# More store stages and count buffers in a four-layer graph kernel, with matrices loaded later and ScalarE's queue reordered

**Profile.** How to read it: one execution, slowest core, us unless ns; L and a number is a source line. 1 busy time by engine, 2 the same in 40 slices (tenths; PEclk the granted TensorE clock), 3 DMA queues, 4 the chain that set the end, 5 groups by cost and what they waited for, 6 DMA issues and landing times.

```text
span 854.3 us, 9938 instructions
## 1 busy us (share of the span) xinstructions
PE 670.0 (78%) x3456; PEld 284.2 (33%) x3456; DVE 613.2 (72%) x1268; ACT 337.6 (40%) x380; POOL 148.2 (17%) x130
## 2 busy tenths in 40 slices
PE   5697858866959777786779977777369999999681
PEld 5233323323324333343334442332242232333230
DVE  0779999634668576584654568789668888888867
ACT  1000000124557343344443366776035555556352
POOL 0000000000000000000000000000008888787650
PEclk9988988987979888988989998999779999999995
DMA  9999940597633974713459997310000745574001
GB/s 329 426 426 425 427 172 4 199 398 286 231 117 132 421 278 155 277 44 126 164 225 429 421 426 313 137 54 1 5 1 1 308 191 204 256 320 161 0 1 42
DMA packets 32864, 182.29 MB, mean 213 GB/s; under 512 B 4395, under 2 KB 18667, under 8 KB 21099
## 3 DMA queue, kind: packets, MB, share of 16 engines
q1 hardware_dynamic: 16684, 170.12, 48.7%
q10 hardware_dynamic: 16128, 11.51, 4.1%
HBM read 169.26 MB, written 12.35 MB: 213 GB/s over the span
## 4 chain that ended last, share of the span: by engine, by line
PE 40%; DVE 32%; DMA 11%; ACT 7%; issue 6%; ACTq 1%; POOL 1%; DVEq 0%; POOLq 0%; SPq 0%
PE banks L608 12%; DMA codes<-work 10%; DVE banks L1248 9%; PE banks L773 8%; ACT work L924 5%; PE banks L815 4%; DVE slots L1342 4%; PE banks L816 3%; DVE work L1298 3%; PE banks L730 2%; PE banks L737 2%; DVE slots L1607 1%; PE banks L591 1%; ACTq L927 1%; DVE stats L1198 1%
## 5 line engine op out<-in xcount | busy, mean ns | idle before, releaser
L608 PE MATMUL banks<-slots,work 128*64 128x384 f32 (+1 forms) x1664 | 334.9, 558 | 15.4 <-issue 9.3
L579 POOL TENSOR_TENSOR slots<-slots 128x512 f32<-128x512 f32 (+1 forms) x126 | 148.0, 1204 | 680.7 <-DVE slots L1607 680.3
L608 PEld LDWEIGHTS banks<-slots,work 128*64 128x64 f32 x1664 | 124.5, 149 | 195.0 <-issue 183.7
L1298 DVE SCALAR_TENSOR_TENSOR work<-slots,work 128x384 uint8<-128x384 f32 (+1 forms) x205 | 121.0, 590 | 77.9 <-ACT work L924 69.1
L924 ACT ACTIVATE work<-work,cols 128x768 uint8<-128x768 uint8 (+1 forms) x104 | 102.6, 987 | 104.9 <-DMA codes<-work 60.7
L1047 ACT ACTIVATE slots<-banks,cols 128x1024 f32<-128x1024 f32 (+1 forms) x91 | 95.6, 1053 | 88.5 <-PE banks L816 71.7
L1248 DVE SCALAR_TENSOR_TENSOR banks<-slots,banks 128x768 f32<-128x768 f32 (+1 forms) x96 | 98.6, 1027 | 3.1
L773 PE MATMUL banks<-slots,work 128*64 128x512 f32 (+1 forms) x364 | 93.1, 592 | 1.4 <-POOL slots L579 1.4
L906 ACT COPY work<-banks 128x384 f32<-128x384 f32 (+1 forms) x32 | 16.2, 506 | 153.2 <-PE banks L608 147.3
L1607 DVE SCALAR_TENSOR_TENSOR slots<-slots,banks 128x1024 f32<-128x1024 f32 (+1 forms) x63 | 71.3, 1139 | 6.3 <-ACT slots L1047 5.5
L962 ACT ACTIVATE slots<-slots,cols 128x1152 uint16<-128x1152 uint8 x54 | 64.8, 1247 | 27.5 <-PE banks L737 27.5
(11 more groups left out here) (181 smaller groups left out, 513.8 us busy)
## 6 DMA issues: line engine op xcount, KB each, us to landing
slots<-a_blocks SPq DMA_DIRECT2D x73, 1664.0 KB, 17.3
slots<-a_blocks SPq DMA_DIRECT2D x4, 6656.0 KB, 19.1
codes<-work ACTq DMA_DIRECT2D x78, 96.0 KB, 2.0
slots<-codes SPq DMA_DIRECT2D x6, 672.0 KB, 12.9
slots<-codes SPq DMA_DIRECT2D x6, 624.0 KB, 10.4
codes<-work ACTq DMA_DIRECT2D x26, 128.0 KB, 1.7
slots<-a_blocks SPq DMA_DIRECT2D x1, 3328.0 KB, 12.1
slots<-codes SPq DMA_DIRECT2D x2, 896.0 KB, 12.5
```

The lines of the kernel that those rows point to most:

```text
L579: pool.tensor_tensor(s, s, a6(t % 2, 2 * h + u, cnt), ALU.mult).then_inc(mul_p, 1)
L608: last = pe.matmul(banks[side * D:(side + 1) * D, c % 2, 0:cnt * P], operand[:, order[at], :], a_slot[:, s0:s0 + cnt, order[at], :], start ...
L1298: dve.scalar_tensor_tensor(split(counts[pair % 2][:, u * w:(u + 1) * w], cnt), a_slot[:, s0:s0 + cnt, NB - 1 - (2 * i + u), :], 0.0, split ...
```

**Old kernel.**

| | before |
|---|---|
| device time, median of 3 | 855.59 us |
| the profiled execution's own time | 856.15 us |
| its span in the trace | 854.3 us |
| PE / VectorE / ScalarE / GpSimd busy | 670.0 / 613.2 / 337.6 / 148.2 us |
| chain that ended last, by engine | PE 40%, DVE 32%, DMA 11%, ACT 7%, issue 6% |
| busy of 320 us from 180 to 500 us: PE / DVE / ACT | 255.6 / 189.8 / 136.0 us |
| mean HBM rate over the span | 213 GB/s |

**Task.**

```python
# layer 0: Chebyshev, adj @ three times
T_curr = adj @ x;  out = x @ W[0] + T_curr @ W[1]
for k in (2, 3):
    T_next = 2 * (adj @ T_curr) - T_prev
    out += T_next @ W[k];  T_prev, T_curr = T_curr, T_next
# layer 1: one more product and a small MLP
u = tanh(concat([X, t]) @ W1 + b1) @ W2 + b2
u += adj @ (X @ B.T) - adj.sum(1) * (X @ B.T)
# layer 2: weights by rank of the non-zeros of a row
mask = adj != 0
rank = cumsum(mask, axis=1); deg = rank[:, -1:]; k = minimum(deg, 100)
pos = rank - (deg - k)
out = (mask * where(pos > 0, 0.5 ** (k - pos), 0)) @ (x @ weight) + bias
# layer 3: pairwise logarithmic maps on a ball, weighted by adj / deg
```

**Modification.**

- Six store stages in the place of four: three in the region they had, three in the space of `cst`, the SBUF tile of the constant matrices. Pairs from product 23 on use the first three alone.
- `cst` is loaded after the stores of its three stages have landed; two preparations on it (`btp`, `lw2`) move from the beginning to VectorE's product 23. Three columns that are wanted early come in a small tile `few_sb`.
- Three count buffers in the place of two, four row-sum buffers in the place of one. `counts_after` runs two products after its counts in the place of one, in step 6 in the place of 10; `base_codes` and the stores of the bases move back by one product as well. All 13 count steps of a chunk follow the turn of the previous product, and of chunk 7 nine of them follow the turn of the last product of the pass.
- In products 24 to 31 ScalarE does its own copies first, then all stores of the product.
- Two pairs move from products 25 and 26 to products 22 and 23 (`PAIRS_IN`).

```diff
-STAGES = 4
+LATE_STAGES, STAGES = 3, 6
-PAIRS_IN = {9: 6, 10: 7, ..., 21: 8, 22: 5, 23: 4, 24: 4, 25: 4, 26: 4}
+PAIRS_IN = {9: 6, 10: 7, ..., 21: 8, 22: 6, 23: 5, 24: 4, 25: 3, 26: 3}
+LATE_PAIRS = sum(count for at, count in PAIRS_IN.items() if at < 23)
...
-        counts = [words(late_codes + 256 * n, 256).bitcast(U8) for n in range(2)]
-        stage = [words(at, 256).bitcast(U8) for at in (late_codes + 512, own + 576, own + 832, own + 1088)]
-        row_sums = words(own + 1088, 256).bitcast(BF16)
+        counts = [words(late_codes + 256 * n, 256).bitcast(U8) for n in range(3)]
+        stage = [words(own + 576 + 256 * n, 256).bitcast(U8) for n in range(LATE_STAGES)] + \
+                [cst[:, 256 * n:256 * (n + 1)].bitcast(U8) for n in range(STAGES - LATE_STAGES)]
+        row_sums = [words(at, 256).bitcast(BF16) for at in (late_codes, late_codes + 256, late_codes + 512, own + 1088)]
+        def stage_of(pair):
+            return pair % STAGES if pair < LATE_PAIRS else (pair - LATE_PAIRS) % LATE_STAGES
+        def stored_from(n, pairs):
+            return 16 * sum(stage_of(pair) == n for pair in range(pairs))
...
# SyncE
-                    sp.dma_start(cst[:, :], consts).then_inc(c_ld, 16)
+                    sp.dma_start(few_sb[:, :], few).then_inc(c_ld, 16)
...
+            for n in range(LATE_STAGES, STAGES):
+                sp.wait_ge(st_done[n], stored_from(n, LATE_PAIRS))
+            sp.dma_start(cst[:, :], consts).then_inc(k_ld, 16)
...
# TensorE, first pass and the beginning of the second
-                        between[10] = lambda n=n: counts_after(n - 1)
+                    if n >= 2:
+                        between[6] = lambda n=n: counts_after(n - 2)
...
-                        if n == 2 * NC + 1:
-                            between[6] = lambda: counts_after(2 * NC - 1)
+                        if n < 2 * NC + 2:
+                            between[6] = lambda n=n: counts_after(n - 2)
...
# ScalarE, products 0 to 23
-                if 2 <= n <= JOBS:
-                    store_base(n - 2)
+                if 3 <= n <= JOBS + 1:
+                    store_base(n - 3)
...
# ScalarE, products 24 to 31
-                store_codes(n, slice(0, 4 if m == 0 else 2))
                 if m == 2 * NC - 1:
                     for u in range(3):
                         decode(u)
                 turned4(m, c)
                 tanh4(m, c)
-                if m:
-                    store_codes(n, slice(2, 4))
                 to_sbuf(n, c, CHUNKS[c])
-                store_codes(n, slice(4, None))
+                store_codes(n, slice(None))
...
# VectorE, count_codes
-                        if at == 0:
-                            dve.wait_ge(b8_st, 16 * (JOBS - 1))
-                    if pair >= 2:
-                        dve.wait_ge(cv, pair - 1)
+                    if pair in (1, 2):
+                        dve.wait_ge(b8_st[NC + pair], 16)
+                    if pair >= 3:
+                        dve.wait_ge(cv, pair - 2)
...
# VectorE, the loop of products
-                if n < 2 * NC:
-                    count_rows(n, range(0, 3))
+                if n == 0:
+                    count_rows(0, range(PAIRS))
+                    fold_rows(0)
                 count_codes(n, slice(0, 2))
                 if n:
                     (back_1, back_2, back_3)[(n - 1) // (2 * NC)]((n - 1) % (2 * NC))
-                if n < 2 * NC:
-                    count_rows(n, range(3, PAIRS))
-                if 1 <= n < 2 * NC:
-                    base_codes(n - 1)
-                if n < 2 * NC:
+                if 1 <= n < 2 * NC - 1:
+                    count_rows(n, range(PAIRS))
                     fold_rows(n)
-                if n == 2 * NC + 1:
-                    base_codes(2 * NC - 1)
+                if n == 2 * NC - 1:
+                    count_rows(n, range(0, 4))
+                if n == 2 * NC:
+                    count_rows(n - 1, range(4, PAIRS))
+                    fold_rows(n - 1)
+                if 2 <= n < 2 * NC + 2:
+                    base_codes(n - 2)
                 count_codes(n, slice(2, None))
+                if n == 6 * NC - 1:
+                    dve.wait_ge(k_ld, 16)
+                    chain(dve.tensor_tensor(const("btp")[:, 0:D], const("btp")[:, 0:D], bt63, ALU.subtract))
+                    chain(dve.tensor_scalar(const("lw2"), const("lw2"), UNSCALE, None, ALU.mult))
+                    dve.sem_inc(k_rdy, 1)
```

More of the change, by code:

```diff
@@ L69 @@
 FIRST_CODES = 14
-STAGES = 4
+LATE_STAGES, STAGES = 3, 6
 WEIGHT_RING = 6
 JOB_ORDER = [6, 7, 0, 1, 2, 3, 4, 5]
-PAIRS_IN = {9: 6, 10: 7, 11: 7, 12: 7, 13: 9, 14: 6, 15: 6, 16: 5, 17: 7, 18: 5, 19: 5, 20: 5, 21: 8, 22: 5, 23: 4, 24: 4, 25: 4, 26: 4}
+PAIRS_IN = {9: 6, 10: 7, 11: 7, 12: 7, 13: 9, 14: 6, 15: 6, 16: 5, 17: 7, 18: 5, 19: 5, 20: 5, 21: 8, 22: 6, 23: 5, 24: 4, 25: 3, 26: 3}
+LATE_PAIRS = sum(count for at, count in PAIRS_IN.items() if at < 23)
 ROW_STEPS = PAIRS + 2
@@ L95 @@
 for _name, _w in (("ident", P), ("btp", D + 1), ("btd", 2 * D), ("w1e", P), ("w1o", P), ("w2", D), ("lw2", D),
-                  ("b2", D), ("lb2", D), ("tcol", 1), ("w1t", 1), ("b1", 1), ("valid", 1), ("unfold", D + 1)):
+                  ("b2", D), ("lb2", D), ("valid", 1), ("unfold", D + 1)):
     COLS[_name] = (_at, _at + _w)
@@ L146, with gnn_kernel @@
 ROOT_PARTS = bf16_parts(struct.unpack("<f", struct.pack("<f", ROOT))[0])
-def gnn_kernel(nc, a_blocks, xt, x_nat, wx, early, consts, late, tri, out):
+def gnn_kernel(nc, a_blocks, xt, x_nat, wx, early, consts, few, late, tri, out):
     with ExitStack() as ctx:
@@ L160, in gnn_kernel @@
         cst = sb("cst", [P, NCONST])
+        few_sb = sb("few_sb", [P, 3])
         tri_sb = sb("tri_sb", [P, 2, P], BF16)
@@ L226, in split_of @@
             return words(spl_at[first] + (j - first) * SPL_W, cnt * SPL_W).bitcast(BF16).rearrange("p (j c) -> p j c", c=3 * D)
-        counts = [words(late_codes + 256 * n, 256).bitcast(U8) for n in range(2)]
-        stage = [words(at, 256).bitcast(U8) for at in (late_codes + 512, own + 576, own + 832, own + 1088)]
-        row_sums = words(own + 1088, 256).bitcast(BF16)
+        counts = [words(late_codes + 256 * n, 256).bitcast(U8) for n in range(3)]
+        stage = [words(own + 576 + 256 * n, 256).bitcast(U8) for n in range(LATE_STAGES)] + \
+                [cst[:, 256 * n:256 * (n + 1)].bitcast(U8) for n in range(STAGES - LATE_STAGES)]
+        row_sums = [words(at, 256).bitcast(BF16) for at in (late_codes, late_codes + 256, late_codes + 512, own + 1088)]
+        assert 256 * (STAGES - LATE_STAGES) <= NCONST
+        def stage_of(pair):
+            return pair % STAGES if pair < LATE_PAIRS else (pair - LATE_PAIRS) % LATE_STAGES
+        def stored_from(n, pairs):
+            return 16 * sum(stage_of(pair) == n for pair in range(pairs))
         assert 896 + 768 <= REGION
@@ L239, in base_of @@
                 return wide_base[:, :] if c == WIDE else words(own + 1344 + 96 * NARROW.index(c), 96).bitcast(U8)
-            return (late_base[:, :], counts[1][:, 0:4 * P], counts[0][:, 0:3 * P], late_base[:, :])[c]
+            return (late_base[:, :], counts[1][:, 0:4 * P], counts[2][:, 0:3 * P], late_base[:, :])[c]
         assert 1344 + 3 * 96 <= REGION
@@ L335, in gnn_kernel @@
         b8 = sem("base_codes_ready")
-        b8_st = sem("base_codes_stored")
-        b8_last = sem("last_base_codes_stored")
+        b8_st = [sem(f"base_codes_stored{n}") for n in range(JOBS)]
+        k_ld = sem("matrices_loaded")
+        k_rdy = sem("matrices_ready")
         b8_ld = [sem(f"base_codes_loaded{c}") for c in range(NC)]
@@ L432, in _ @@
                 load_rows(c, 1)
-            sp.wait_ge(b8_st, 16 * (JOBS - 1))
-            sp.wait_ge(b8_last, 16)
+            sp.wait_ge(b8_st[NC], 16)
+            sp.wait_ge(b8_st[NC + 1], 16)
             for c in range(NC):
@@ L460, in _ @@
             for n in range(STAGES):
-                sp.wait_ge(st_done[n], 16 * len(range(n, JOBS * PAIRS, STAGES)))
+                sp.wait_ge(st_done[n], stored_from(n, JOBS * PAIRS))
+            for n in range(JOBS):
+                sp.wait_ge(b8_st[n], 16)
             load_codes(0, 0)
@@ L635, in counts_after @@
                 w = CHUNKS[c][1] * P
-                pe.matmul(banks[:, 6 + n % 2, 0:w], tri_sb[:, 0, :], row_sums[:, 0:w], start=True, stop=True)\
+                pe.matmul(banks[:, 6 + n % 2, 0:w], tri_sb[:, 0, :], row_sums[n % 4][:, 0:w], start=True, stop=True)\
                     .then_inc(after, 1)
@@ L667, in turn4 @@
                 k, (s0, cnt) = m // NC, CHUNKS[c]
+                if m == 0:
+                    pe.wait_ge(k_rdy, 1)
                 pe.wait_ge(xf_rdy, (1 - k) * NC + (c + 1))
@@ L912, in store_base @@
                 act.wait_ge(b8, n + 1)
-                act.dma_start(codes[n][:, 0:CHUNKS[n % NC][1] * P], base_of(n)).then_inc(b8_st if n < JOBS - 1 else b8_last, 16)
```

(40 more changed lines are left out.)

**Outcome.** The edit saved 4.8% of the run time.

| | before | after |
|---|---|---|
| device time, median | 855.51 us (853.35 to 858.8) | 814.16 us (811.64 to 817.02) |
| ratio, 95% interval | | 0.9515 (0.9471 to 0.9559) |
| profiled execution: own time, span | 856.15, 854.3 us | 817.02, 815.2 us |
| granted TensorE clock, mean of the span | 0.905 | 0.926 |

A forecast was written before the change was run, and what follows sets the result against it. Two stretches were taken to bind TensorE, served by ScalarE and VectorE in program order: the end of the first pass, and 165 to 500 us. Sum: 855.6 - 11 - 26 - 10 + 6 = about 815 us, range 798 to 838.

The forecast's parts named there:

- the end of the first pass: Last product of the first pass: nine row counts and a fold moved behind its turn save TensorE about 11 us.
- The stages: From 165 to 500 us: six store stages for four cut TensorE's 43.5 us wait for product copies to about 17: 26 us.
- ScalarE's own copies first: From 165 to 500 us: some 10 of TensorE's 15.3 us of waits for copies of the turned rows go.
- What was to be given back: Later base 6 store (third pair waits some 13 us), matrices due before product 24, last loads setting the pace: 6 us lost.
- The third count buffer: From 165 to 500 us: the third count buffer alone adds little; no size given.

**Why the prediction was right, and where its terms were off.**

The main cause of the 41 us is two separate repairs of ScalarE's queue, of about equal size: six store stages (the buffers from which pairs of codes are sent to HBM), whose loss alone costs 22 us (836.1 us with four), and ScalarE's own copies ahead of the stores in products 24 to 31, whose loss alone costs 20 us (832.3 us). With both undone the kernel took 852.2 us, 0.9952 of the kernel before. The forecast of 815 us, 798 to 838, had these two mechanisms right. That it met the 814.2 us within 1 us was luck: its four terms, -11, -26, -10 and +6, were in truth about 0, -21, -17 and a few us, most of them already inside the first, and the errors cancelled. The term that failed outright is the one for the end of the first pass.

- **The stages (predicted 26 us): the right mechanism, a somewhat smaller effect.** Products 10 to 23, from ScalarE's copy of product 9 to that of product 23, took 206.4 us before, 185.2 after, and 205.6 with four stages and all else changed: 20 to 21 us. What was mis-sized is the wait: the sum took each store by itself, 12.5 us long, so that every stage more covers 1.4 us of it, and had ScalarE's 60.7 us of waits for stages fall to 0.4 of that and TensorE's 43.5 us to about 17. They fell to 48.3 and 33.0 us. The stores do not land one by one: six that were issued over 11 us beside a burst of loads landed within 1.5 us of each other at its end, and the median from issue to landing beside the loads rose from 9.7 to 11.3 us, the longest from 17.0 to 20.9. There two more stages are two more pairs in a burst, and not 1 us off every pair's wait, as the sum had it. Part of what the waits did not give came with the clock, which the sum had left out: the granted clock of this stretch rose from 0.86 to 0.90 as its gaps shrank, and TensorE did the same records in 150.6 us in place of 156.6.
- **ScalarE's own copies first (predicted 10 of the 15.3 us that TensorE waited for ScalarE's copies of the turned rows): right, and too small.** Products 24 to 31 took 126.6 us before, 109.7 after, and 126.1 with the stores put back in front: 16 to 17 us. The waits of TensorE for the turned rows fell from 15.9 to 4.5 us in this stretch, about the forecast; the granted clock, 0.93 before and 0.97 after, gave 3.5 us of busy time that the forecast had left out. The wait was not for a stage but for VectorE: ScalarE stood up to 5.5 us before pairs not yet counted (13.4 us in all before, 0.9 after), with the turned rows behind them in its queue.
- **The end of the first pass (predicted 11 us, measured about 0): the step that failed.** The change moves nine row counts of VectorE behind its turn of the last product of the pass, and the forecast had TensorE go on 11 us sooner for it. The turn did come 7.8 us earlier (149.68 against 157.44 us), but the copy of product 8 only 3.6 us and that of product 9 0.3 us later. The counts that were put behind the turn still stand in front of something: base 6 is made after them, at 160.2 us, its store lands at 169.6 among the loads of the second pass, VectorE waits 5.4 us for it, and ScalarE, which copies product 9 only after it has cut the third pair, stands behind that. With the row counts put back to their old order ScalarE copied product 9 at 170.9 us, 1.3 us earlier, and product 31 at the same 467.1 us; that kernel took 817.2 us, not told apart from the change. VectorE, busy 108.6 of the 112 us from 48 to 160 us, paces this pass: with the stores of the bases put behind ScalarE's copies, copies came up to 12 us earlier and the last turn only 0.9 us.
- **What was to be given back (predicted 6 us).** The third pair did wait for base 6, but 5.4 us in place of 13; it cost about 4 us at product 9 and belongs to the term above. The later matrices cost nothing: their 449.5 KB were issued at 353.99 us and landed 3.4 us later, and VectorE came to them at 360.81 without a wait. Three late stages cost ScalarE one wait of 6.1 us, beside the loads, before the last pair of product 24, and behind it TensorE 2.7 us of waiting for the turned rows in product 25.
- **The third count buffer (said to add little).** With two count buffers the kernel took 818.3 us, 5.5 us (5 either way) behind the change by the ratios, but the copy of product 31 came only 0.6 us later, though VectorE's waits for ScalarE's cuts rose from 43 to 50 us (160 to 462 us): they were for the most part off the path.

**What to carry to other kernels.**

Where an engine's queue holds both its own work for the critical path and transfers or copies that wait for others, put the own work first, and count the stages of the rest by what must be sent while the other traffic runs (here stores took a median of 11 us beside the loads and landed together at the end of a burst), not by the time alone (1.7 us). Moving work behind the step it delayed gains nothing while the engine stays full and something needed soon (here a base and its store) still hangs on the moved work. Gaps of TensorE cost twice here (from product 9's turn to the copy of product 23 its idle time fell by 13 us and its busy time for the same records by 6): price the stretch from copy to copy, with its clock, and not the waits alone. A sum that comes out right can be made of wrong terms; here only the runs with one part undone told which.

**What the runs showed of the hardware that was not expected.**

A lead of 3 us was lost again, most of it to TensorE's clock. This is read from one execution of each kernel. The changed kernel copied product 24 at 369.87 us, the kernel with the row counts in the old order at 373.20; both copied product 25 at 390.5 (390.58 and 390.45). In both, ScalarE waited about 6 us for a late stage before the last pair of product 24, and TensorE behind it for the turned rows in product 25. Windows of the changed kernel, and from TensorE's timeline the first instruction after that wait and the records of the product that follow:

```profile
380.00:385.00 5.00, 2.33 (x12) 1.16 (x9) 0.96 (x5) 3.84 (x5) 0.00 (x0) 0.85 0.97 381
385.00:391.00 6.00, 6.00 (x18) 2.40 (x19) 5.48 (x12) 1.45 (x3) 0.00 (x0) 0.56 0.09 31
...
384.09 1.22 PE L707 MATMUL banks<-cst,work 128*128 128x128 f32 x4 [2.67 <-ACT work L972]
...
386.95 4.87 PE L628 MATMUL banks<-slots,work 128*64 128x512 f32 x16
```

and of the kernel with the old order of the row counts:

```profile
380.00:385.00 5.00, 4.75 (x22) 1.26 (x18) 0.00 (x0) 1.15 (x1) 0.00 (x0) 1.00 1.02 427
385.00:391.00 6.00, 4.05 (x22) 2.16 (x24) 3.85 (x12) 4.27 (x6) 0.00 (x0) 1.00 0.59 234
...
386.95 0.71 PE L707 MATMUL banks<-cst,work 128*128 128x128 f32 x4 [2.21 <-ACT work L972]
...
388.46 3.23 PE L628 MATMUL banks<-slots,work 128*64 128x512 f32 x16
```

After a wait of 2.67 us for the turned rows the changed kernel ran the rest of product 25 mostly at the lower level (0.56 granted; the levels are 1.2 and 2.4 GHz), its 16 records of the chunk product in 4.87 us; after a wait of 2.21 us the other kept 1.00 and took 3.23 us for the same 16. Of the lead of 3.3 us, 0.5 us went in the longer wait and 3.0 us in the slower records behind it. The kernel with two count buffers has the like at product 24: a wait of 3.19 us, and then 4.93 us for the 16 records. The Trainium skill, "TensorE: Matmul & The Clock Gate", section "Part 1: The HAM clock gate", says that the low level is the default and that activity releases it; the rows agree that the fall followed a gap, 0.85 and then 0.56 behind it.
